# Square roots of the Mamba mixer on VectorE by Newton steps, and SiLU applied where the projections are copied

## The edit

SiLU is applied to z in the copy out of PSUM, with its table loaded at the start of the block, and no longer at the block's end. In the mixer block the roots of three blocks' mean squares and of two blocks' variances are made on VectorE by 11 small dependent operations (a bit-level first guess and three Newton steps), in three goes: in batch 2 (mean square of block 0), in batch 5 (mean square of block 1 and variance of block 0, together) and ahead of batch 7 (mean square of block 2 and variance of block 1). ScalarE's roots and their table loads go; one load of Sqrt's table, for the third block, stands before the last batch's squares. Keys and values are made as before.

```diff
@@ first block, ScalarE
-                    nc.scalar.copy(Z[:, n, :], bank(ZX[c])[:, 0:DI])
+                    nc.scalar.activation(Z[:, n, :], bank(ZX[c])[:, 0:DI], ACT.Silu)
                     nc.scalar.copy(XS[:, n, :], bank(ZX[c])[:, DI:2 * DI]).then_inc(z_saved[c], 1)
...
-                def gate_tokens(k):
-                    n = slice(GATE_AT[k], GATE_AT[k + 1])
-                    for c in range(CH):
-                        act.wait_ge(z_saved[c], B)
-                    nc.scalar.activation(Z[:, n, :], Z[:, n, :], ACT.Silu).then_inc(z_gated, 1)
-
+                warm(ACT.Silu)
                 keep_xnT(0)
...
                     if s == 6:
                         angles()
-                        warm(ACT.Silu)
-                    if s > 6:
-                        gate_tokens(s - 7)
                 warm(ACT.Exp)
@@ second block, GpSimd
                 def scale_block(r):
-                    pool.wait_ge(rms_made, r + 1)
+                    pool.wait_ge(roots_made, r + 1)
                     pool.wait_ge(raw_saved, PRIME + 2 * r + 2)
                     for t in rows_of(r):
-                        nc.gpsimd.tensor_scalar(XC[:, t, :], XC[:, t, :], rs[:, 2, t:t + 1], None, ALU.mult).then_inc(scale_steps, 1)
+                        nc.gpsimd.tensor_scalar(XC[:, t, :], XC[:, t, :], NV[:, r, 1, t % 4:t % 4 + 1], None, ALU.mult).then_inc(scale_steps, 1)
...
                 def normalise_block(r):
-                    pool.wait_ge(var_made, r + 1)
+                    pool.wait_ge(roots_made, r + 2)
                     pool.wait_ge(scaled, r + 1)
...
@@ second block, ScalarE
-                def roots(b):
-                    warm(ACT.Sqrt)
-                    if b in VARIANCES:
-                        r = VARIANCES[b]
-                        act.wait_ge(var_ready, r + 1)
-                        nc.scalar.activation(st[:, 2, 4 * r:4 * r + 4], st[:, 1, 4 * r:4 * r + 4], ACT.Sqrt).then_inc(var_made, 1)
-                    r = SCALES[b]
-                    act.wait_ge(rms_ready, r + 1)
-                    nc.scalar.activation(rs[:, 2, 4 * r:4 * r + 4], rs[:, 1, 4 * r:4 * r + 4], ACT.Sqrt).then_inc(rms_made, 1)
...
-                    if b in SCALES:
-                        roots(b)
-                        if b < B - 2:
-                            warm(ACT.Exp)
                 second_part(0)
                 save_yt(B - 2)
                 save_state(B - 1)
+                warm(ACT.Sqrt)
                 square_y(B - 1)
                 save_yt(B - 1)
@@ second block, VectorE
                 def mean_square(r):
-                    n = slice(4 * r, 4 * r + 4)
                     dve.wait_ge(raw_saved, PRIME + 2 * r + 2)
-                    v(nc.vector.tensor_scalar(rs[:, 1, n], rs[:, 0, n], 1.0 / DI, EPS, ALU.mult, ALU.add))
-                    nc.vector.reciprocal(rs[:, 1, n], rs[:, 1, n]).then_inc(rms_ready, 1)
+                    v(nc.vector.tensor_scalar(NV[:, r, 0, 0:4], rs[:, 0, 4 * r:4 * r + 4], 1.0 / DI, EPS, ALU.mult, ALU.add))
...
-                    v(nc.vector.tensor_scalar(st[:, 0, n], MV[:, n, 1], EPS, None, ALU.add))
-                    nc.vector.reciprocal(st[:, 1, n], st[:, 0, n]).then_inc(var_ready, 1)
+                    v(nc.vector.tensor_scalar(NV[:, r + 1, 0, 4:8], MV[:, 4 * r:4 * r + 4, 1], EPS, None, ALU.add))
+
+                def roots(k, n):
+                    val, inv, err = (NV[:, k, i, 0:n] for i in range(3))
+                    v(nc.vector.tensor_scalar(inv.bitcast(i32), val.bitcast(i32), 1, None, ALU.logical_shift_right))
+                    v(nc.vector.tensor_scalar(inv.bitcast(i32), inv.bitcast(i32), -1.0, RSQRT_SEED, ALU.mult, ALU.add))
+                    for step in range(3):
+                        v(nc.vector.scalar_tensor_tensor(err, inv, -0.5, val, ALU.mult, ALU.mult))
+                        v(nc.vector.tensor_tensor(err, err, inv, ALU.mult))
+                        v(nc.vector.scalar_tensor_tensor(inv, err, 1.5, inv, ALU.add, ALU.mult))
+                    dve.sem_inc(roots_made, 1)
...
-                    if b in SCALES:
-                        mean_square(SCALES[b])
+                    if b in (2, 5):
+                        mean_square(b // 3)
+                        roots(b // 3, 4 if b == 2 else 8)
                     gate_y(b)
-                    if b in VARIANCES:
-                        variances(VARIANCES[b])
+                    if b in (4, 6):
+                        variances(b // 2 - 2)
...
-                dve.wait_ge(z_gated, len(GATE_AT) - 1)
                 body(0, 0, first=True)
                 for b in range(1, B - 1):
                     body(b, b % 2)
+                mean_square(2)
+                roots(2, 8)
                 body(B - 1, 1, last=True)
```

More of the change, by code:

```diff
@@ L113 @@
 NORM_STEPS = 3
-GATE_AT = (0, 4, 10, 16)
 QUARTERS = 4
-VAR_AT, TURN_UNIT, VAR_DONE = 12, 57, 3 + 2 * 3
+VAR_AT, TURN_UNIT = 12, 57
 MID_E, MID_U, MID_DT, MID_CUM, K_STEPS = 2, 3, 11, 15, 3
@@ L222, in build @@
         warmth = sb("warmth", [P, 24])
+        NV = sb("NV", [P, 3, 3, 8])
         SCR = sb("SCR", [P, SCRATCH])
@@ L388, in build @@
             mid_vec, mid_act, cum_made = S_("mid_vec"), S_("mid_act"), S_("cum_made")
-            trig_arg, z_gated = S_("trig_arg"), S_("z_gated")
+            trig_arg = S_("trig_arg")
             XN, ZX, BCB, CTXB, KV, STACK = 0, (1, 2), (3, 7), (4, 5, 6, 4), (1, 2), (0, 3)
@@ L795, in build @@
             q_in_dram = [S_(f"q_in_dram{r}") for r in range(4)]
-            SCALES = {2: 0, 4: 1, 6: 2}
-            VARIANCES = {4: 0, 6: 1}
+            roots_made = S_("roots_made")
             def rows_of(r):
@@ L887, in normalise_block @@
                 def normalise_block(r):
-                    pool.wait_ge(var_made, r + 1)
+                    pool.wait_ge(roots_made, r + 2)
                     pool.wait_ge(scaled, r + 1)
                     for t in rows_of(r):
-                        last = nc.gpsimd.tensor_scalar(XC[:, t, :], X[:, t, :], MV[:, t, 0:1], st[:, 2, t:t + 1], ALU.subtract, ALU.mult)
+                        last = nc.gpsimd.tensor_scalar(XC[:, t, :], X[:, t, :], MV[:, t, 0:1], NV[:, r + 1, 1, 4 + t % 4:5 + t % 4],
+                                                       ALU.subtract, ALU.mult)
                     last.then_inc(normed, 1)
@@ L1064, in keep_raw @@
                     nc.vector.tensor_copy(XC[:, n, :], bank(SEG)[:, 0:L].rearrange("p (c d) -> p c d", c=CH)).then_inc(raw_saved, 1)
-                v = Steps(dve, var_steps)
+                v = Steps(dve, S_("root_steps"))
                 def mean_square(r):
-                    n = slice(4 * r, 4 * r + 4)
                     dve.wait_ge(raw_saved, PRIME + 2 * r + 2)
-                    v(nc.vector.tensor_scalar(rs[:, 1, n], rs[:, 0, n], 1.0 / DI, EPS, ALU.mult, ALU.add))
-                    nc.vector.reciprocal(rs[:, 1, n], rs[:, 1, n]).then_inc(rms_ready, 1)
+                    v(nc.vector.tensor_scalar(NV[:, r, 0, 0:4], rs[:, 0, 4 * r:4 * r + 4], 1.0 / DI, EPS, ALU.mult, ALU.add))
                 def variances(r):
-                    n = slice(4 * r, 4 * r + 4)
                     dve.wait_ge(scaled, r + 1)
@@ L1411, in root_variance @@
                 def root_variance(r):
-                    act.wait_ge(var_ready, r + 1)
+                    act.wait_ge(var_ready, r - 1)
                     nc.scalar.activation(st[:, 2, 4 * r:4 * r + 4], st[:, 1, 4 * r:4 * r + 4], ACT.Sqrt).then_inc(var_made, 1)
@@ L1427, in second_part @@
                     nc.scalar.copy(QP[:, 1, tokens(r)], QF[:, tokens(r)]).then_inc(q_second, 1)
-                act.wait_ge(rms_ready, len(blocks))
+                act.wait_ge(rms_ready, 1)
                 nc.scalar.activation(rs[:, 2, NT - 4:], rs[:, 1, NT - 4:], ACT.Sqrt).then_inc(rms_made, 1)
@@ L1510, in _ @@
                 v = Steps(dve, var_steps)
-                v.k = VAR_DONE
                 def mean_square(r):
@@ L1786, in scale_block @@
                 def scale_block(r):
-                    pool.wait_ge(rms_made, r + 1)
+                    pool.wait_ge(rms_made, 1)
                     for t in range(4 * r, 4 * r + 4):
@@ L1794, in normalise_block @@
                 def normalise_block(r):
-                    pool.wait_ge(var_made, r + 1)
+                    pool.wait_ge(var_made, r - 1)
                     pool.wait_ge(scaled, r + 1)
```

## The program it belongs to

```python
x = x + attn(layernorm(x)); x = x + xattn(layernorm(x), ctx, ctx); x = x + ffn(layernorm(x))

def attn(x):                      # the mixer
    zxbcdt = x @ W_in             # z, xs, B, C, dt
    ...                           # h = decay * rotate(h) + dt * B x;  y = h C
    y = y + D_skip * xs
    y = y * silu(z)
    y = y * rsqrt(mean(y * y) + 1e-05) * norm_weight
    return y @ W_out

def layernorm(x):
    return (x - mean(x)) / sqrt(var(x) + 1e-05)
```

## The kernel as it stood

| | |
|---|---|
| time, median of 3 | 852.53 us (851.29 to 853.36) |
| profiled execution, its own time | 844.45 us |
| its span | 842.6 us |
| granted TensorE clock, mean | 0.947 |
| busy: TensorE, VectorE, ScalarE, GpSimd | 776.3, 691.4, 567.1, 151.7 us |
| projections, keys and values | to about 91 us |
| mixer | about 91 to 187 us |
| start of attention to its steady part | 187 to 242 us |
| ScalarE's table loads in all | 16, 20.5 us (1283 ns each) |

### One profiled run, no edit

How to read it: one execution, slowest core, us unless ns; L and a number is a source line. 1 busy time by engine, 2 the same in 40 slices (tenths; PEclk the granted TensorE clock), 3 DMA queues, 4 the chain that set the end, 5 groups by cost and what they waited for, 6 DMA issues and landing times.

```text
span 842.6 us, 15953 instructions
## 1 busy us (share of the span) xinstructions
PE 776.3 (92%) x5892; PEld 318.1 (38%) x5892; DVE 691.4 (82%) x1374; ACT 567.1 (67%) x1136; POOL 151.7 (18%) x296
## 2 busy tenths in 40 slices
PE   3886598877989999999999999999999999999997
PEld 2554376651223333333333333333333333333545
DVE  5366598748989999999999999999999999654663
ACT  2655445542258888888888888888888888876130
POOL 2044588649210000000000000000000000000000
PEclk9999799975579999999999999999999999999999
DMA  6143000011100000000000000000000000000000
GB/s 183 50 146 87 1 2 2 1 41 34 40 10 16 1 19 2 15 19 1 17 18 1 17 16 4 15 7 13 15 2 18 16 2 2 3 1 1 14 12 26
DMA packets 19916, 18.70 MB, mean 22 GB/s; under 512 B 6904, under 2 KB 16128, under 8 KB 19840
## 3 DMA queue, kind: packets, MB, share of 16 engines
q1 hardware_dynamic: 19840, 17.70, 7.3%
HBM read 14.46 MB, written 2.62 MB: 20 GB/s over the span
## 4 chain that ended last, share of the span: by engine, by line
PE 73%; DVE 2%; SPq 1%; DMA 0%; ACT 0%; issue 0%; POOL 0%; DVEq 0%
PE PS L1903 24%; PE PS L1894 15%; PE PS L1883 14%; PE PS L1855 9%; PE PS L1993 2%; PE PS L1971 2%; PE PS L1973 2%; PE PS L1914 1%; DVE XS L1542 1%; SPq L1340 1%; PE PS L1843 1%; PE PS L1859 1%; PE PS L1983 1%; PE PS L1932 0%; PE PS L1950 0%; DVE st L1527 0%
## 5 line engine op out<-in xcount | busy, mean ns | idle before, releaser
L1542 DVE TENSOR_REDUCE XS<-PS 128x1 f32<-128x512 f32 (+1 forms) x832 | 499.1, 662 | 27.9 <-PE PS L1855 25.9
L1472 ACT ACTIVATE Z<-PS 128x512 f32<-128x512 f32 x832 | 429.6, 602 | 84.2 <-PE PS L1894 81.8
L1855 PE MATMUL PS<-KSall,SCR 64*128 64x512 bf16 x768 | 263.1, 401 | 5.6 <-DVE XS L1542 5.6
L1894 PE MATMUL PS<-SCR,XS 64*128 64x512 bf16 x832 | 230.4, 378 | 2.9 <-DMA SCR<-XS 2.9
L1883 PE MATMUL PS<-SCR,KSall 64*128 64x512 bf16 x832 | 233.1, 381 | 0.0
L1903 PE MATMUL PS<-Z,Vall 128*32 128x512 f32 x1664 | 221.6, 605 | 0.6 <-ACT Z L1472 0.6
L1883 PEld LDWEIGHTS PS<-SCR,KSall 64*128 64x128 bf16 x832 | 58.3, 94 | 169.8 <-ACT Z L1472 142.6
L1855 PEld LDWEIGHTS PS<-KSall,SCR 64*128 64x128 bf16 x768 | 58.2, 94 | 91.7 <-DVE XS L1542 68.1
L1894 PEld LDWEIGHTS PS<-SCR,XS 64*128 64x128 bf16 x832 | 59.9, 95 | 49.0 <-DMA SCR<-XS 3.4
L1783 POOL TENSOR_TENSOR ONall<-XS 128x32 f32<-128x32 f32 x64 | 13.4, 241 | 331.9 <-PE PS L1894 284.4
L1903 PEld LDWEIGHTS PS<-Z,Vall 128*32 128x32 f32 x1664 | 32.7, 108 | 49.1 <-ACT Z L1472 38.8
(11 more groups left out here) (252 smaller groups left out, 790.5 us busy)
## 6 DMA issues: line engine op xcount, KB each, us to landing
SCR<-in_ctx SPq DMA_DIRECT2D x8, 768.0 KB
SCR<-q_parts SPq DMA_DIRECT2D x64, 48.0 KB
q_parts<-SCR SPq DMA_DIRECT2D x36, 32.0 KB
X<-in_x SPq DMA_DIRECT2D x2, 512.0 KB, 4.9
SCR<-q_parts SPq DMA_DIRECT2D x32, 32.0 KB
out<-X SPq DMA_DIRECT2D x4, 256.0 KB, 2.3
SCR<-q_parts SPq DMA_DIRECT2D x32, 16.0 KB
SCR<-XS SPq DMA_DIRECT2D x32, 6.0 KB
```

The costliest lines, as they stand in the source:

```text
L1472: nc.scalar.activation(PB[(p * KT + kt) % PBUFS][:, j, :], bank(fill_bank(n)), ACT.Exp).then_inc(fill_taken, 1)
L1542: nc.vector.tensor_reduce(out, of, axis=AX.X, op=ALU.max, negate=True).then_inc(unit_taken, 1)
L1855: last = nc.tensor.matmul(bank(slot), Q[:, qt * P:(qt + 1) * P], K[:, s * 512:(s + 1) * 512], start=True, stop=True)
L1894: nc.tensor.matmul(bank(fill_bank(n)), KSR[p // 2 % 2][rows, kt * P:(kt + 1) * P], QR[p % QBUFS][rows, j // 2 * 512:(j // 2 + 1) * 512], s ...
```

## Measured

Run time went up by 0.84%.

| | before | after |
|---|---|---|
| time, median of 10 runs each, on the same chips | 848.65 us | 856.54 us |
| ratio after to before, 95% interval | | 1.0084 (1.0066 to 1.0102) |
| profiled execution: its span | 842.6 us | 855.9 us |
| granted TensorE clock, mean | 0.947 | 0.932 |
| busy: TensorE, VectorE, ScalarE, GpSimd | 776.3, 691.4, 567.1, 151.7 us | 786.3, 700.6, 557.9, 149.3 us |

The kernel became slower by 0.84%, 7.1 us of 848.65 by the ratio (7.9 us by the two medians). In the two traces the mixer starts 3.6 us earlier and then takes 12.9 us longer, so it ends 9.4 us later. The two spans differ by more, 13.3 us.

A forecast was written before the change was run, and what follows sets the result against it. It took the chains ahead of attention as bounding, with nothing changing from 242 us on. Terms +0.3 - 2.9 - 0.3 + 4.5 = +1.6 us gave 854.1 us, range 849.0 to 858.5.

The forecast's parts named there:

- its three cases: Whole kernel against before: faster, chance 0.25; within 0.2%, chance 0.32; slower, chance 0.43.
- Removing SiLU from the end of the first block: End of key and value stage: SiLU's 1.49 us and its 1.28 us table load leave the path, about -2.9 us.
- Batch 2, roots on VectorE in place of ScalarE's loads: Mixer, batch 2: 2.8 us of ScalarE's loads go, 11 VectorE steps add 2.3 us or more; gain about 0.3 us.
- GpSimd's lateness: Mixer, batch 5: GpSimd waits for VectorE's roots until 156.6 us; the seventh C comes at 169.8 us, 5.9 us later.
- What that lateness costs: TensorE, in order, holds batch 6's outputs behind the late C; the mixer ends about 4.5 us later.
- about 1 us to spare: Before, the seventh C was ready at 163.96 us and ScalarE took it turned at 165.62; taken off the delay.
- a little given back: Batch 6's dropped roots return little, as ScalarE's second part waits for GpSimd anyway; no separate size given.
- The rival, VectorE's load as such: Mixer: the 33 steps added to VectorE cost by their own length; moving one go changes at most 1 us; no chance given.

## Review

### Why the prediction was right about slower, and too small by a factor of more than four

The prediction expected a little slower (+1.6 us, 0.2%, with slower the likeliest of its three cases), and the kernel became slower by 0.84%, about 7 us. The direction and its reason stood; the sum did not. That the measured 856.54 us lies between the stated 849.0 and 858.5 us is luck: these stood around 852.53 us, the median of three runs of the kernel before, and ten runs gave 848.65. Laid around that, the range would have ended at 854.6 us.

**Main cause.** The roots with which GpSimd normalises the first block of tokens came from VectorE in batch 5 (counted from 0), and no longer from ScalarE after batch 4. GpSimd sat idle for 8.03 us, then worked for 13.0 us until it had batch 7's C, which is prepared in batch 6's period, and TensorE, in order, stood 3.81 us in front of that C with its clock at 0.50. Batch 6 took 17.7 us from gate to gate; it took 9.1 us before. The mixer grew from 95.0 to 107.9 us. With exactly these VectorE steps moved one batch earlier, and their number unchanged, the mixer took 97.8 us, and the whole kernel 1.0% less than with the change as it was made. (Times "into the mixer" below count from its first GpSimd instruction, at 91.24 us before and 87.68 us after; gating is VectorE's multiply of Y by Z.)

**Removing SiLU from the end of the first block: right in kind.** Forecast were -2.9 us, with up to 0.3 us given back by the table load at the start. The mixer started 3.6 us earlier in the trace of the change and in that of this part alone, and 1.1 to 2.6 us earlier in three others with the same first block. The load at the start cost nothing, since the first copy still waited 0.83 us for TensorE behind it. With this part alone the kernel took 845.1 us, 0.53% less than before (0.24 to 0.81%).

**Batch 2, roots on VectorE in place of ScalarE's loads: the sign was wrong.** Forecast was a gain of 0.3 us, from 2.8 us of loads against at least 2.3 us of 11 small steps. The 11 steps held VectorE for 4.2 us, as operations of 0.17 us took up to 0.96 us while GpSimd worked. They stand ahead of the gating of Y, for which TensorE waits, while ScalarE's loads had stood behind it. The gating came 4.9 us later into the mixer; 3.1 us of that were left a batch later, and 1.2 us at batch 5's gating. TensorE's wait was 3.76 us, and then its clock was at 0.50 until about 133 us: turning Y took 1.09 us for 0.66 and the projection 1.92 us for 1.13.

The Trainium skill, page "SBUF — State Buffer", section "Who interferes with whom", says that a VectorE instruction with two inputs in SBUF contends with a GpSimd instruction that reads SBUF, and that the ports they share are an exclusive lock. The trace agrees: steps with two SBUF inputs took 0.16 us when free and 0.55 or 0.96 us beside GpSimd, and ended within 0.02 us of the end of GpSimd's instruction (at 121.99 and 122.98 us, against 121.97 and 122.97).

**GpSimd's lateness: right in kind, too small by 2.4 us.** Forecast were its start at 156.6 us and batch 7's C at 169.8 us, 5.9 us later than before; measured 155.67 and 168.68. These times from the span's start agree to about a microsecond only because the mixer as a whole started 3.6 us earlier. Into the mixer, the start is at 68.0 us, against a forecast of 65.4, and the C at 81.0 us: 8.3 us later than before. The lateness of batch 2 that was left (1.2 us) is one part of the difference.

**What that lateness costs: mis-sized, and this is the step that failed.** The prediction passed on 4.5 us to the mixer's end: 5.9 us less about 1 us to spare and a little given back, with the work behind the wait at the lengths it had before. From batch 5's gating to the mixer's end, the mixer lost 11.7 us (38.4 us against 26.7). Two things make the difference. The first is the longer lateness: with useless matmuls put into TensorE's waits, and the waits' cause left in place, 7.4 us of the 11.7 remained, and not 4.5 (these 7.4 us hold a stretch of batch 7 in which the clock still fell to 0.50, as it had in the kernel before). The second is the clock. The waits of 1.00, 1.12, 0.75 and 3.81 us between 157 and 169 us came with a clock of 0.50 from about 161 to 178 us, so that the outputs took 1.81 us for 1.00, and each half of the decay sums about 2 us for 1.08 and 1.02. From turning C to the next decays it took 7.5 us; before, 4.0 us. With the useless matmuls the clock stayed at 1.00 there, that stretch was back at 4.0 us, the mixer was 6.3 us shorter (4.3 us of it behind batch 5's gating) and the kernel 0.7% faster. So about half of the mixer's loss of 12.9 us came back with the clock.

The Trainium skill, page "TensorE: Matmul & The Clock Gate", section "What's actually happening", says that the lower clock is the default state and that activity lifts it. The trace agrees: with the useless matmuls as the only edit, the granted clock from 162 to 176 us was 1.00 and no longer 0.50. By that rule an estimate of a wait has to price the stretch behind it too.

**The rival, VectorE's load as such.** With the same number of steps and the one go a batch earlier, the mixer was only 2.9 us longer than before, and from batch 5's gating on as short as before (26.8 us). So the length of the steps, set against the dropped loads, accounts for no more than 2.9 us. With one Newton step in place of three the kernel took 0.55% less, but batch 6 still took 18.0 us: shorter steps help, and do not remove the cause.

**Where it closes.** By the traces, -3.6 us at the first block and +12.9 us in the mixer give +9.4 us; the measured difference is 7.1 us, with an interval of 5.6 to 8.7 us. The 0.7 us above that interval is open; the profiled execution of the change (857.7 us, median 856.54) was one of its longer ones, and the start of the mixer varied by 2.5 us between kernels with the same first block.

### What to carry to other kernels

When work is moved from one engine to another, look first at who waits for its result and at what that waiter does next: here an engine that was off the path (GpSimd) got its input one batch later and took TensorE with it. Make such a result as soon as its inputs exist, even at the price of the same operations on a fuller engine. And price a new TensorE wait of some microseconds with the work behind it at half the clock as well; here 6.3 of 12.9 us came back when the clock was held up.

### What the runs showed of the hardware that was not expected

TensorE's clock answers to small differences in its waits. In batch 3 it stayed at 1.00 behind a wait of 2.88 us in the kernel before, and fell behind waits of 3.13 us (with SiLU at the copies as the only change) and of 2.32 and 0.38 us (with one Newton step in place of three). In batch 7, with the second go a batch earlier, it stayed at 1.00 behind a wait of 2.16 us (the projection took 1.13 us); with the useless matmuls it fell behind a wait of 2.17 us (1.98 us). No single length of a wait separates these cases.

A VectorE operation on 4 columns was held far beyond its own 0.17 us while GpSimd cleared buffers at the start of attention. Before, and after the change:

```profile
198.93 2.89 DVE L1527 TENSOR_SCALAR st<-MV 128x4 f32<-128x4 f32 x1
```

```profile
208.31 5.72 DVE L1513 TENSOR_SCALAR st<-MV 128x4 f32<-128x4 f32 x1
```

GpSimd's timeline of the kernel after:

```profile
208.42 2.73 POOL L1797 MEMSET SCR<- 128x1024 bf16 x3
211.09 1.49 POOL L1798 MEMSET XS<- 128x1664 bf16 x1
212.52 1.49 POOL L1799 MEMSET XS<- 128x1664 bf16 x1
```

The operation ended where a memset ends, before at 201.82 us with the third and after at 214.03 us with the fifth. In the four other kernels' traces it took 5.72 to 5.94 us, also in that with SiLU at the copies as the only change, so the 2.8 us between before and after hardly come from the roots; they may be chance of the one profiled execution. That the two are tied is read from these times; no run took the memsets away, and whether the 2.8 us reached the span is not shown.
